# The opening stage of a two-layer transformer kernel: three modulation products given PSUM banks of their own and an earlier place, and five products added whose results nobody reads

## The chip, the cores and the metric

One Trainium2 chip, eight NeuronCores in two dies of four. All eight run the same program on their own data and exchange nothing, so a core is never held up by another. The metric is the device time of the slowest core, in microseconds (us); of several executions the median is taken. Each core has TensorE (PE, with its weight loads shown apart as PEld), VectorE (DVE), ScalarE (ACT), GpSimd (POOL), and SyncE (SP), which issues the loads.

## The reference

Two adaptive-layer-norm blocks, one after the other. What matters here is the head of the first one (`c` is the conditioning vector, 4 batches, width 128):

```python
mod = (_silu(L0_c) @ L0_wmod).reshape(L0_c.shape[0], 6, 1, -1)
sa, ca, ga, sb, cb, gb = (mod[:, k] for k in range(6))       # shortened
h = _layernorm(x, axis=-1) * (1 + ca) + sa
x = x + ga * _L0_attn_ref(h, ...)        # path attention: q, k, v, conv, silu, cos/sin, a triangular solve
h = _layernorm(x, axis=-1) * (1 + cb) + sb
x = x + gb * _L0_ffn_ref(h, ...)
mod = (_silu(L1_c) @ L1_wmod).reshape(L1_c.shape[0], 6, 1, -1)
...
```

So there are two layers with six modulation rows each. The first attention needs only `sa` and `ca` of layer 0 to begin; the other rows are used much later.

## The kernel before

Each core holds one batch (512 tokens in four tiles of 128) and computes half of the second layer's output. The program is a row of blocks (`start`, `sweep`, `path_attention`, `project_out0`, `feed_forward`, `full_attention`, `feed_forward`, `store`). **Between two blocks stands a barrier: no engine begins the next block until all have ended the one before.** Inside a block each engine runs its own list in the order in which it is written, and the lists meet only at semaphores.

`start` is the block in question. Its names:

- `modulation(k)`, L350: one 384-column product, half a layer's six rows: k = 0 and 1 are layer 0, k = 2 and 3 are layer 1. All four write the PSUM bank `pm`; so product k waits for `mod_copied`, the count of copies that ScalarE has made out of `pm` (`copy_mod(k)`, L428). Only k = 0 is needed in this block (by VectorE's layer norm).
- `project` (L361), `widen` (L367) and `values` (L374): the projections of `hT`, the transposed normalised input. `values(1)` waits for ScalarE to have read `values(0)` out of the bank `vp`.
- L405 transposes the head mask `quad`; ScalarE copies it to `expand`.
- L411 (eight small products) sums the squares of the direction vectors `keep_w` over each head; VectorE makes a reciprocal of them (L514, L515); L420 (eight products) spreads it over the head's rows; VectorE multiplies it into `keep_bw` (L521).
- The three later modulation products stand at the very end of TensorE's list, and their copies at the end of ScalarE's, between the two copies `keep_moved`.

`sweep` follows. Its first VectorE instructions are the products `prod` (L568), one for each of two groups of heads; TensorE's `dots` (L635) consume them, and VectorE's L577 reads the result. Every fp32 product shows as two matmul records in the trace. The PSUM tile `four` has four banks, by name `tp`, `lowp`, `q0`, `q1`.

Of the kernel before, what the change touches and what calls it, by code (L numbers as in the profile page):

```python
# [29 lines left out]
LAYERS = 2  # L30
# [6 lines left out]
NG = H0 // HG  # L37
# [137 lines left out]
class Names:  # L175
# [11 lines left out]
    def sem(self, name):  # L187
        return self.ctx.enter_context(self.nc.semaphore(f"{self.stage}_{name}"))
# [56 lines left out]
def start(nc, a, keep):  # L245

    with ExitStack() as ctx:
        m = Names(nc, ctx, "start")
        cond, cond_act = m.sb("cond", [P, LAYERS]), m.sb("cond_act", [P, LAYERS])
        cond_wide = m.sb("cond_wide", [P, LAYERS, P])  # L250
        wmod = m.sb("wmod", [P, LAYERS, 6 * D])
# [7 lines left out]
        hT = m.sb("hT", [P, T])  # L259
# [9 lines left out]
        pm, wide0, wide1, vp = (m.ps(n, [P, 512]) for n in ("pm", "wide0", "wide1", "vp"))  # L269
        four = m.ps("four", [P, TT, 512])  # L270
        tp, lowp, q0, q1 = (four[:, k, :] for k in range(TT))
        wide, qb = [wide0, wide1], [q0, q1]
        sem = m.sem
        wmod_in = [sem(f"wmod_in{k}") for k in range(3)]
        cond_in, x_in, ident_in, table_in, proj_in, same_in = (sem(n) for n in (
            "cond_in", "x_in", "ident_in", "table_in", "proj_in", "same_in"))
        cond_ready, wide_ready, mod_done, mod_copied, angle_steps, theta_ready, tables_ready = (sem(n) for n in (
            "cond_ready", "wide_ready", "mod_done", "mod_copied", "angle_steps", "theta_ready", "tables_ready"))
# [8 lines left out]
        MODS = 3 * D  # L287

        with nc.Block() as block:
# [58 lines left out]
            @block.tensor  # L348
            def _(pe):
                def modulation(k):  # L350
                    layer, half = k // 2, k % 2
                    if k:
                        pe.wait_ge(wmod_in[min(k, 2)], 16)
                        pe.wait_ge(mod_copied, k)
                    nc.tensor.matmul(pm[:, 0:MODS], cond_wide[:, layer, :], wmod[:, layer, half * MODS:(half + 1) * MODS],
                                     start=True, stop=True).then_inc(mod_done, 1)

                def project(n, j, k):
                    if k >= 2:
                        pe.wait_ge(q_read, k - 1)  # L360
                    nc.tensor.matmul(qb[k % 2][:], w["qkvb"][:, n, j * P:(j + 1) * P], hT[:], start=True, stop=True)\  # L361
                        .then_inc(q_done, 1)

                def widen(n):
                    if n >= 2:
                        pe.wait_ge(conv_ready, n - 1)
                    nc.tensor.matmul(wide[n % 2][:], w["w2T"][:, CONV[n] * P:(CONV[n] + 1) * P], low[:],  # L367
                                     start=True, stop=True).then_inc(wide_done, 1)

                def values(half):  # L370
                    if half:
                        pe.wait_ge(v_read, 1)
                    for t in range(2):
                        ins = nc.tensor.matmul(vp[:, t * 2 * P:(t + 1) * 2 * P], hT[:, (2 * half + t) * P:(2 * half + t + 1) * P],  # L374
                                               w["qkvb"][:, 2, :], start=True, stop=True)
                    ins.then_inc(v_done, 1)

                pe.wait_ge(wmod_in[0], 16)
                pe.wait_ge(wide_ready, 1)
                modulation(0)  # L380
                pe.wait_ge(ident_in, 16)
                pe.wait_ge(h_ready, 1)
                for t in range(TT):
                    ins = nc.tensor.transpose(tp[:, t * P:(t + 1) * P], h[:, t, :], keep["ident"][:])
                ins.then_inc(hT_done, 1)
                pe.wait_ge(proj_in, 16 * 5)
                pe.wait_ge(hT_ready, 1)
                nc.tensor.matmul(lowp[0:LOWR, :], w["w1T"][:], hT[:], start=True, stop=True).then_inc(low_done, 1)
                project(0, 0, 0)
                project(0, 1, 1)  # L390
                pe.wait_ge(low_ready, 1)
                widen(0)
                widen(1)
                project(1, 0, 2)
                project(1, 1, 3)
                widen(2)
                project(3, 0, 4)
                project(3, 1, 5)
                widen(3)
                values(0)  # L400
                values(1)
                pe.wait_ge(same_in, 16)
                pe.wait_ge(keep["placed"], NG + 1)
                for g in range(NG):
                    ins = nc.tensor.transpose(tp[:, g * P:(g + 1) * P], quad[:, g, :, :].rearrange("p b h -> p (b h)"), keep["ident"][:])  # L405
                ins.then_inc(expand_done, 1)
                pe.wait_ge(conv_ready, 3)
                pe.wait_ge(sq_ready, NG)
                for b in range(TT):
                    for g in range(NG):  # L410
                        ins = nc.tensor.matmul(wide[0][b * NG * HG:(b + 1) * NG * HG, 0:P], quad[:, g, b, :],  # L411
                                               sq[:, g, b * P:(b + 1) * P], start=(g == 0), stop=(g == NG - 1))
                ins.then_inc(norm_done, 1)
                pe.wait_ge(inverse_ready, 1)
                pe.wait_ge(expand_ready, 1)
                pe.wait_ge(q_read, 3 * NG)
                for g in range(NG):
                    for b in range(TT):
                        rows = slice(b * NG * HG, (b + 1) * NG * HG)
                        ins = nc.tensor.matmul(four[:, b, g * P:(g + 1) * P], expand[rows, g, :], squares[rows, :],  # L420
                                               start=True, stop=True)
                    ins.then_inc(norm_done, 1)
                for k in range(1, 2 * LAYERS):
                    modulation(k)

            @block.scalar
            def _(act):
                def copy_mod(k):  # L428
                    act.wait_ge(mod_done, k + 1)
                    nc.scalar.copy(keep["mod"][:, k // 2, k % 2 * 3:k % 2 * 3 + 3, :].rearrange("p a b -> p (a b)"),  # L430
                                   pm[:, 0:MODS]).then_inc(mod_copied, 1)

                act.wait_ge(cond_in, 16)
                nc.scalar.activation(cond_act[:], cond[:], ACT.Silu).then_inc(cond_ready, 1)
# [21 lines left out]
                for half in range(2):  # L456
                    act.wait_ge(v_done, half + 1)
                    nc.scalar.copy(keep["v"][:, 2 * half:2 * half + 2, :, :].rearrange("p t g f -> p (t g f)"), vp[:])\
                        .then_inc(v_read, 1)
                act.wait_ge(expand_done, 1)  # L460
                nc.scalar.copy(expand[:].rearrange("p g f -> p (g f)"), tp[:, 0:NG * P]).then_inc(expand_ready, 1)
                for g in range(NG):
# [1 line left out]
                    nc.scalar.activation(sq[:, g, :], keep["w"][g][:].rearrange("p i c -> p (i c)"), ACT.Square).then_inc(sq_ready, 1)  # L464
                act.wait_ge(h_ready, 1)
                act.wait_ge(q_read, 2 * NG)
                for k in range(2 * LAYERS):
                    copy_mod(k)
                    if k < NG:

                        nc.scalar.copy(keep["moved"][k][:], keep["k"][k][:])

            @block.vector
            def _(vec):
# [1009 lines left out]
```

## Time and profile before

| | |
|---|---|
| time, median of 3 runs | 434.24 us (433.49 to 445.04) |
| the profiled execution's own time | 434.68 us |
| its span on the slowest core (core 5) | 432.9 us |
| spans of the eight cores | 427.8 to 432.9 us |
| PE busy | 351.0 us, 81% |
| DVE busy | 337.9 us, 78% |
| ACT busy | 186.3 us, 43% |
| POOL busy | 145.9 us, 34% |

The span goes from a core's first to its last instruction; the time has some 1.8 us more. TensorE's clock has two levels, 1.2 and 2.4 GHz; the profile writes the granted clock as 0.50 or 1.00 of full speed, and a mean of the two over a stretch that has both. On core 5 the mean over the span is 0.897. At the very beginning of the program, until the first change of level is recorded, the profile writes 1.00 whatever the clock is.

### The profile page before, as it was taken

The page shows a single profiled execution, that of the slowest core. Times are in us where ns is not written, and L with a number is a line of the kernel's source. Part 1 is how long each engine was busy: PE and PEld are TensorE (multiplying, and loading weights), DVE is VectorE, ACT ScalarE, POOL GpSimd, SP SyncE. Part 2 cuts the span into 40 slices and gives each one's busy share as a digit, 9 for nine tenths or more (in the row PEclk, how much of TensorE's full clock was granted, in tenths as well). Part 3 has the DMA queues.
Part 4 walks back from the last instruction along what each step waited for, and adds up shares of the span by engine and source line. Part 5 has one row for each costly group of instructions (what it writes and reads, how often), then busy time and mean ns, then how long its engine had stood idle before and what let it go on. Part 6 is the DMA issues. An engine that isn't in the chain of part 4 may idle for free. (4 is left out here: it accounts for less than half of the span.)

```text
span 432.9 us, 7868 instructions; the slowest of 8 cores (427.8 to 432.9 us)
## 1 busy us (share of the span) xinstructions
PE 351.0 (81%) x2804; PEld 199.4 (46%) x2804; DVE 337.9 (78%) x779; ACT 186.3 (43%) x539; POOL 145.9 (34%) x174
## 2 busy tenths in 40 slices
PE   1675776775699898999999999658769989998775
PEld 0223344342565555555555455434535445555533
DVE  4687399999887978988888988768945777767584
ACT  1274100003366666676877766013012466565121
POOL 7990256661568646463233640010010000000000
PEclk9995599998855899999999999978698999999959
DMA  6920000000000000000000000000000000000000
GB/s 172 299 87 0 3 0 0 0 2 0 2 2 2 3 2 3 2 3 2 2 2 4 0 2 2 2 1 0 2 1 1 0 2 0 2 0 2 1 2 12
DMA packets 3754, 6.69 MB, mean 15 GB/s; under 512 B 1611, under 2 KB 2635, under 8 KB 3499
## 3 DMA queue, kind: packets, MB, share of 16 engines
q1 hardware_dynamic: 3603, 5.92, 4.5%
q8 instruction: 23, 0.38, 0.4%
q0 software_dynamic: 112, 0.26, 0.3%
q14 instruction: 16, 0.13, 0.1%
HBM read 6.05 MB, written 0.13 MB: 14 GB/s over the span
## 5 line engine op out<-in xcount | busy, mean ns | idle before, releaser
L798 PE MATMUL path_s<-keep_z,path_bdq 64*64 64x8 f32 (+62 forms) x504 | 78.6, 426 | 5.9 <-ACT keep_prob L874 5.7
L790 PE MATMUL path_z<-keep_z,path_bdh 64*64 64x8 f32 (+61 forms) x496 | 72.3, 417 | 3.8 <-DVE path_bdq L746 3.8
L874 ACT ACTIVATE keep_prob<-path_s,path_nmax 128x8 f32<-128x8 f32 (+42 forms) x128 | 61.0, 478 | 23.8 <-DVE path_nmax L889 22.6
L741 DVE COPY keep_probT<-path_t 128x128 f32<-128x128 f32 (+3 forms) x128 | 56.5, 482 | 13.8 <-PE path_t L808 13.8
L889 DVE TENSOR_REDUCE path_nmax<-path_s 128x1 f32<-128x8 f32 (+42 forms) x128 | 54.8, 428 | 4.4
L808 PE MATMUL path_t<-keep_ident,keep_prob 128*128 128x128 f32 x320 | 53.6, 300 | 0.7 <-DVE keep_probT L741 0.7
L862 ACT COPY keep_z<-path_z 128x8 f32<-128x8 f32 (+61 forms) x124 | 43.1, 369 | 24.8 <-PE path_z L790 23.2
L746 POOL TENSOR_TENSOR path_bdh<-keep_seen,keep_same 128x256 f32<-128x256 f32 x31 | 26.6, 859 | 70.3 <-PE path_s L798 60.5
L808 PEld LDWEIGHTS path_t<-keep_ident,keep_prob 128*128 128x128 f32 x320 | 35.5, 148 | 24.2 <-ACT keep_prob L874 12.5
L635 PE MATMUL sweep_v<-keep_probT,keep_same 128*128 128x512 f32 (+7 forms) x64 | 28.4, 571 | 18.6 <-DVE keep_probT L568 18.6
L790 PEld LDWEIGHTS path_z<-keep_z,path_bdh 64*64 64x64 f32 x496 | 31.1, 154 | 26.7 <-issue 15.2
L798 PEld LDWEIGHTS path_s<-keep_z,path_bdq 64*64 64x64 f32 x504 | 30.1, 153 | 12.2 <-ACT keep_prob L874 11.1
L1293 ACT ACTIVATE att_prob<-att_s,att_nmax 128x512 f32<-128x512 f32 x32 | 21.7, 683 | 19.8 <-DVE att_nmax L1344 19.8
L618 POOL TENSOR_TENSOR sweep_kprod<-keep_moved,keep_w 128x64 f32<-128x64 f32 (+6 forms) x14 | 18.9, 1348 | 33.0 <-DVE keep_moved L590 16.8
L1312 POOL COPY att_wide<-att_rinv 128x256 f32<-128x256 f32 x8 | 3.2, 400 | 73.9 <-DVE att_rinv L1348 73.9
L746 POOL TENSOR_TENSOR path_bdq<-keep_seen,keep_same 128x256 f32<-128x256 f32 x31 | 27.1, 875 | 0.0
L605 ACT COPY keep_z<-keep_moved 128x512 f32<-128x512 f32 x4 | 4.1, 1138 | 51.0 <-DVE keep_moved L590 51.0
L825 PE MATMUL path_o<-keep_probT,keep_v 128*32 128x128 f32 (+3 forms) x640 | 24.8, 289 | 0.3 <-DVE keep_probT L741 0.3
L874 ACT ACTIVATION_READ_ACCUMULATOR keep_prob<-path_s,path_nmax 128x1 f32 x128 | 24.9, 195 | 0.0
L635 PEld LDWEIGHTS sweep_v<-keep_probT,keep_same 128*128 128x128 f32 x64 | 11.0, 206 | 26.9 <-DVE keep_probT L568 21.3
L887 DVE COPY path_s<-keep_lg 128x8 f32<-128x8 f32 x128 | 20.5, 161 | 3.1 <-PE path_s L798 2.2
L1344 DVE TENSOR_REDUCE att_nmax<-att_s 128x2 f32<-128x1024 f32 x16 | 19.5, 1221 | 4.3 <-PE att_s L1208 4.2
(234 smaller groups left out, 646.0 us busy)
## 6 DMA issues: line engine op xcount, KB each, us to landing
keep_wqkvT<-in_wqkvT SPq DMA_DIRECT2D x1, 1536.0 KB
keep_wg<-in_wg SPq DMA_DIRECT2D x1, 704.0 KB
start_qkvb<-in_qkvb SPq DMA_DIRECT2D x1, 512.0 KB, 6.2
keep_b_v<-in_b_v SPq DMA_DIRECT2D x1, 512.0 KB
keep_woT<-in_woT SPq DMA_DIRECT2D x1, 512.0 KB
start_wmod<-in_wmod SPq DMA_DIRECT2D x2, 192.0 KB, 6.2
start_wmod<-in_wmod SPq DMA_DIRECT2D x1, 384.0 KB, 6.7
keep_wd<-in_wd SPq DMA_DIRECT2D x1, 352.0 KB
```

What stands on the lines that cost most here:

```text
L635: ins = nc.tensor.matmul(ps_v[g][:, lo:c0 + BANK, :].rearrange("p c n -> p (c n)"), keep["same"][:], prod[g][:, lo:c0 + BANK, :].rearrange ...
L741: nc.vector.tensor_copy(probT[r][kb % 2][:, 0:j, i % BCH, :], ps_t[n % 2][:, 0:j * P].rearrange("p (j f) -> p j f", f=P))\
L746: return eng.tensor_tensor(dst[:].rearrange("p c (h d) -> p c h d", d=HD), src[:, :, k * BCH:(k + 1) * BCH].rearrange("p d c -> p c d").un ...
L790: ins = nc.tensor.matmul(ps_z[n % 2][rows, 0:C * i], bdh[r][i // BCH % 2][rows, i % BCH, :], now[rows, :], start=True, stop=True)
L798: ins = nc.tensor.matmul(ps_s[n % 3][rows, 0:C * i], bdq[r][i // BCH % 2][heads, i % BCH, :], now[heads, :], start=True, stop=True)
L808: ins = nc.tensor.transpose(ps_t[n % 2][:, j * P:(j + 1) * P], prob[r][i % BCH][:, j * P:(j + 1) * P], keep["ident"][:])
L825: ins = nc.tensor.matmul(ps_o[q0:q0 + QH * HD, (r * OCH + at) * QH * C:(r * OCH + at + BCH) * QH * C] .rearrange("p (c f) -> p c f", c=BCH ...
L862: nc.scalar.copy(z[r][(i + 1) % 2][:, 0:C * i], ps_z[n % 2][:, 0:C * i]).then_inc(z_copied, 1)
L874: nc.scalar.activation(prob[r][i % BCH][:, 0:size(i)], ps_s[n % 3][:, 0:size(i)], ACT.Exp, bias=nmax[:, col:col + 1], accum_out=rsum[:, co ...
L887: nc.vector.tensor_copy(ps_s[n % 3][:, C * i:size(i)], lg[r][:, C * i:size(i)]).then_inc(own_in, 1)
L889: nc.vector.tensor_reduce(nmax[:, col:col + 1], ps_s[n % 3][:, 0:size(i)], AX_X, ALU.max, negate=True).then_inc(max_done, 1)
L1293: nc.scalar.activation(prob[n % 2][k][:], ps_s[n % 2][:, k, :], ACT.Exp, bias=nmax[:, n, k:k + 1], accum_out=rsum[:, n, k:k + 1]).then_inc ...
```

## The change

`modulation(k)` for k = 1, 2, 3 gets the banks `lowp`, `wide1` and `q0` in place of the shared `pm`, and loses its wait for the copy before it. The three products move up to where TensorE has ended `values(0)`; the second of them now waits for the fourth convolution to be read out of `wide1`, the third for the projections to be read out of `q0`. ScalarE copies products 1 and 3 right behind the first value copy, and products 0 and 2 behind the squares; L420 (L432 in the changed file), which writes `lowp` and `q0`, waits for the first two copies. Besides, five products are added whose results nobody reads: a second copy of `modulation(0)`'s product into `q1` right behind it, and four calls of `busy`, a 512-column product of the identity matrix with `hT`: one ahead of `values(1)`, one behind the transposes of `quad`, and two into `vp` at the end of TensorE's list.

```diff
+        mod_bank = [pm, lowp, wide1, q0]
@@ TensorE
                     if k:
                         pe.wait_ge(wmod_in[min(k, 2)], 16)
-                        pe.wait_ge(mod_copied, k)
-                    nc.tensor.matmul(pm[:, 0:MODS], cond_wide[:, layer, :], ...
+                    nc.tensor.matmul(mod_bank[k][:, 0:MODS], cond_wide[:, layer, :], ...
+                def busy(bank):
+                    nc.tensor.matmul(bank, keep["ident"][:], hT[:], start=True, stop=True)
                 modulation(0)
+                nc.tensor.matmul(q1[:, 0:MODS], cond_wide[:, 0, :], wmod[:, 0, 0:MODS], start=True, stop=True)
...
                 values(0)
+                modulation(1)
+                pe.wait_ge(conv_ready, 4)
+                modulation(2)
+                pe.wait_ge(q_read, 3 * NG)
+                modulation(3)
+                busy(q1)
                 values(1)
...
                 ins.then_inc(expand_done, 1)
-                pe.wait_ge(conv_ready, 3)
+                busy(q1)
                 pe.wait_ge(sq_ready, NG)
...
-                pe.wait_ge(q_read, 3 * NG)
+                pe.wait_ge(mod_copied, 2)
...
-                for k in range(1, 2 * LAYERS):
-                    modulation(k)
+                pe.wait_ge(v_read, 2)
+                busy(vp[:])
+                busy(vp[:])
@@ ScalarE
                     nc.scalar.copy(keep["v"]...(half)..., vp[:])
+                    if half == 0:
+                        copy_mod(1)
+                        copy_mod(3)
...
-                for k in range(2 * LAYERS):
-                    copy_mod(k)
-                    if k < NG:
-                        nc.scalar.copy(keep["moved"][k][:], keep["k"][k][:])
+                copy_mod(0)
+                copy_mod(2)
+                for g in range(NG):
+                    nc.scalar.copy(keep["moved"][g][:], keep["k"][g][:])
```

TensorE's list from the value products to the end of `start`, before:

```order
L374 MATMUL start_vp<-start_qkvb,start_hT 128x256 x4
L405 MATMUL start_four<-keep_ident,start_quad 128x128 x2
L411 MATMUL start_wide<-start_sq,start_quad 32x128 x8
L420 MATMUL start_four<-start_squares,start_expand 128x128 x8
L355 MATMUL start_pm<-start_wmod,start_cond_wide 128x384 x3
L289 UNCONDITIONAL_BRANCH
```

And the same stretch of the changed kernel (L381 is `busy`; L417, L423 and L432 are L405, L411 and L420 of before):

```order
L374 MATMUL start_vp<-start_qkvb,start_hT 128x256 x2
L355 MATMUL start_four<-start_wmod,start_cond_wide 128x384
L355 MATMUL start_wide<-start_wmod,start_cond_wide 128x384
L355 MATMUL start_four<-start_wmod,start_cond_wide 128x384
L381 MATMUL start_four<-start_hT,keep_ident 128x512
L374 MATMUL start_vp<-start_qkvb,start_hT 128x256 x2
L417 MATMUL start_four<-keep_ident,start_quad 128x128 x2
L381 MATMUL start_four<-start_hT,keep_ident 128x512
L423 MATMUL start_wide<-start_sq,start_quad 32x128 x8
L432 MATMUL start_four<-start_squares,start_expand 128x128 x8
L381 MATMUL start_vp<-start_hT,keep_ident 128x512 x2
L290 UNCONDITIONAL_BRANCH
```

The three modulation products (L355) left the end for the place between the two pairs of value products, and four `busy` products stand around them.

ScalarE's list over the same stretch, before:

```order
L458 COPY keep_v<-start_vp 128x512 [waits start_v_done] x2
L461 COPY start_expand<-start_four 128x256 [waits start_expand_done]
L464 ACTIVATE start_sq<-keep_w 128x512 [waits start_w_raw] x2
L430 COPY keep_mod<-start_pm 128x384 [waits start_mod_done,start_q_read,start_h_ready]
L471 COPY keep_moved<-keep_k 128x512
L430 COPY keep_mod<-start_pm 128x384 [waits start_mod_done]
L471 COPY keep_moved<-keep_k 128x512
L430 COPY keep_mod<-start_pm 128x384 [waits start_mod_done] x2
L289 UNCONDITIONAL_BRANCH
```

And of the changed kernel:

```order
L471 COPY keep_v<-start_vp 128x512 [waits start_v_done]
L443 COPY keep_mod<-start_four 128x384 [waits start_mod_done] x2
L471 COPY keep_v<-start_vp 128x512 [waits start_v_done]
L477 COPY start_expand<-start_four 128x256 [waits start_expand_done]
L480 ACTIVATE start_sq<-keep_w 128x512 [waits start_w_raw] x2
L443 COPY keep_mod<-start_pm 128x384 [waits start_mod_done,start_q_read,start_h_ready]
L443 COPY keep_mod<-start_wide 128x384 [waits start_mod_done]
L487 COPY keep_moved<-keep_k 128x512 x2
L290 UNCONDITIONAL_BRANCH
```

Two of the four copies now stand between the value copies, and none stands behind the `keep_moved` copies.

## Rows read from the trace of the kernel before

**Rows 1.** Cores: span and mean granted clock of the slowest.

```profile
core 5: 432.9 us, clock 0.897
```

**Rows 2.** Timeline, core 5, 20 to 45 us: start, duration, engine, instruction [idle before].

```profile
22.35 1.98 PE L361 MATMUL start_four<-start_hT,start_qkvb 128*128 128x512 f32 x4
...
28.28 1.13 PE L374 MATMUL start_vp<-start_qkvb,start_hT 128*128 128x256 f32 x4
...
29.96 0.75 DVE L498 SCALAR_TENSOR_TENSOR start_cv<-start_wide,start_conv,start_cv 128x510 f32<-128x510 f32 x1
...
33.90 0.56 ACT L458 COPY keep_v<-start_vp 128x512 f32<-128x512 f32 x1
...
34.51 2.07 PE L374 MATMUL start_vp<-start_qkvb,start_hT 128*128 128x256 f32 x4 [5.10 <-ACT keep_v L458]
...
36.64 1.09 DVE L506 TENSOR_TENSOR keep_w<-start_wraw,start_part 128x512 f32<-128x512 f32 x1
...
37.36 1.16 ACT L464 ACTIVATE start_sq<-keep_w 128x512 f32<-128x512 f32 x2
...
38.67 1.11 PE L411 MATMUL start_wide<-start_sq,start_quad 128*32 128x128 f32 x16 [1.66 <-ACT start_sq L464]
...
41.18 1.24 PE L420 MATMUL start_four<-start_squares,start_expand 32*128 32x128 f32 x16 [1.40 <-DVE start_squares L515]
...
42.48 1.28 DVE L521 TENSOR_TENSOR keep_bw<-keep_bw,start_four 128x512 f32<-128x512 f32 x2 [1.36 <-PE start_four L420]
```

**Rows 3.** Timeline, core 5, 44 to 60 us.

```profile
46.94 1.62 PE L355 MATMUL start_pm<-start_wmod,start_cond_wide 128*128 128x384 f32 x2 [0.66 <-ACT keep_mod L430]
48.59 0.48 ACT L430 COPY keep_mod<-start_pm 128x384 f32<-128x384 f32 x1 [1.80 <-PE start_pm L355]
...
49.38 1.71 DVE L568 TENSOR_TENSOR keep_probT<-keep_seen,keep_bw 128x576 f32<-128x576 f32 x2 [5.61 <-PEq L289]
...
50.44 2.47 PE L635 MATMUL sweep_v<-keep_probT,keep_same 128*128 128x64 f32 x4 [1.89 <-DVE keep_probT L568]
...
52.95 0.76 DVE L577 TENSOR_TENSOR keep_probT<-sweep_v,keep_w 128x576 f32<-128x576 f32 x1 [1.86 <-PE sweep_v L635]
...
55.43 1.35 PE L635 MATMUL sweep_v<-keep_probT,keep_same 128*128 128x128 f32 x4 [0.32 <-DVE keep_probT L568]
```

**Rows 4.** Stretches of 1 us, core 5: busy time by engine, granted clock, DMA.

```profile
33.00:34.00 1.00, 0.00 (x0) 0.00 (x0) 1.00 (x2) 1.00 (x3) 0.19 (x1) 0.90 0.00 0
...
54.00:55.00 1.00, 1.00 (x4) 0.38 (x2) 1.00 (x3) 0.00 (x0) 0.28 (x1) 0.86 0.00 0
```

**Rows 5.** Timeline, core 5, the first 20 us: TensorE.

```profile
13.31 1.09 PE L384 MATMUL start_four<-keep_ident,start_h 128*128 128x128 f32 x4 [3.68 <-DVE start_h L241]
...
16.98 3.54 PE L361 MATMUL start_four<-start_hT,start_qkvb 128*128 128x512 f32 x4
```

**Rows 6.** Loads: line, count, KB each, us from issue to landing.

```profile
start_wmod<-in_wmod SPq DMA_DIRECT2D x1, 384.0 KB, 6.7
```

**Rows 7.** Longer stretches of core 5, columns as in rows 4 (PE, PEld, DVE, ACT, POOL).

```profile
20.00:30.00 10.00, 9.41 (x21) 3.28 (x20) 8.04 (x12) 6.37 (x9) 8.97 (x15) 1.00 0.40 157
29.40:33.80 4.40, 0.01 (x1) 0.00 (x0) 2.10 (x4) 4.37 (x7) 3.61 (x7) 1.00 0.00 0
41.20:44.10 2.90, 2.79 (x18) 1.42 (x18) 1.28 (x2) 0.07 (x1) 0.00 (x0) 0.50 0.01 3
50.90:54.30 3.40, 3.40 (x8) 1.97 (x9) 1.54 (x4) 0.00 (x0) 0.64 (x2) 0.50 0.02 5
...
56.00:60.00 4.00, 2.57 (x10) 1.28 (x8) 4.00 (x10) 0.00 (x0) 1.83 (x4) 1.00 0.00 0
...
102.10:105.50 3.40, 1.14 (x3) 0.66 (x4) 3.37 (x3) 2.07 (x2) 1.12 (x1) 1.00 0.00 0
```

**Rows 8.** The last 24 us, on core 5 and on core 7.

```profile
407.40:431.20 23.80, 17.72 (x56) 9.20 (x56) 16.49 (x52) 5.34 (x11) 0.98 (x2) 0.71 0.00 1
...
407.40:431.20 23.80, 10.53 (x42) 5.69 (x42) 14.34 (x42) 3.91 (x7) 0.00 (x0) 0.91 0.02 7
```

More of the change, by code:

```diff
@@ L353, in modulation @@
                         pe.wait_ge(wmod_in[min(k, 2)], 16)
-                        pe.wait_ge(mod_copied, k)
-                    nc.tensor.matmul(pm[:, 0:MODS], cond_wide[:, layer, :], wmod[:, layer, half * MODS:(half + 1) * MODS],
+                    nc.tensor.matmul(mod_bank[k][:, 0:MODS], cond_wide[:, layer, :], wmod[:, layer, half * MODS:(half + 1) * MODS],
                                      start=True, stop=True).then_inc(mod_done, 1)
@@ L430, in copy_mod @@
                     nc.scalar.copy(keep["mod"][:, k // 2, k % 2 * 3:k % 2 * 3 + 3, :].rearrange("p a b -> p (a b)"),
-                                   pm[:, 0:MODS]).then_inc(mod_copied, 1)
+                                   mod_bank[k][:, 0:MODS]).then_inc(mod_copied, 1)
                 act.wait_ge(cond_in, 16)
```

## The prediction

> **What bounds the kernel now.** I read the cores first: the same program takes 427.8 us on the fastest and 432.9 us on the slowest, core 5 [rows 1], and the time is the slowest one's. Over the whole span TensorE and VectorE are both busy four fifths, which says nothing about this change; it lies in the first 50 us, so the rest of the reading is the timeline there. It shows two things.
>
> First, the end of `start`. VectorE ends its last work in the block at 42.48 + 1.28 = 43.76 us [rows 2]. Then, behind the last product that anybody waits for in the block (L420), come three turns of product and copy through one bank: 1.62 us of TensorE, 0.48 us of ScalarE and the hand-overs, until ScalarE's last copy ends at 48.59 + 0.48 = 49.07. The sweep's first VectorE instruction starts at 49.38 [rows 3], 0.31 us later: that is the barrier. VectorE stood idle for 5.61 us, and with the exception of the three products nothing was left to do. This is a serial tail on the path.
>
> Second, the clock. Between `values(0)` and `values(1)` TensorE pauses from 29.4 to 34.5 us [rows 2], at full clock still until about 33.8 (0.90 in the microsecond from 33 to 34), then at half, and full speed comes back only in the microsecond from 54 to 55 [rows 4]. What half costs: two 512-column products take 3.54 us at half [rows 5] and 1.98 at full, `values` 2.07 and 1.13 [rows 2], so the factor is 0.55. (The profile's 1.00 ahead of 20 us is unknown, not full: the 3.54 us of rows 5 are those of half.) Under half lie L411, L420, the three modulation products, and the sweep's first `dots` with 2.47 us, where the next ones, of more columns, take 1.35 [rows 3].
>
> **The change part by part.**
>
> *The second copy of modulation(0).* One more 384-column product of 1.62 us at half [rows 3], in the 3.68 us for which TensorE waits, up to 13.31, for the input of the transposes [rows 5]. It fits, and what is queued behind it waits for that input anyway: 0. Bounds: 0, and a gain of 2 us in rival D.
>
> *Modulation 1 to 3 and the first `busy`, in the pause.* At full clock three products of 0.9 and one of 1.0 us. The second waits for the fourth convolution (29.96 + 0.75 = 30.7 [rows 2]), so they end about 33.5, before `values(1)` can start: that waits for ScalarE's copy, which ends at 34.46 [rows 2]. Queued behind the new wait is only `values(1)`. Cost 0. The weights they wait for are among the first loads that SyncE issues and landed 6.7 us after their issue [rows 6], long before 29 us. In return the pause shrinks from 5.1 to about 1 us.
>
> *ScalarE's queue.* Copies 1 and 3 (0.48 each) follow the first value copy, 34.46 to 35.4. The second value copy has its input at 35.6 at full clock (36.6 before), so it is not pushed. The second square cannot start before VectorE's L506 ends at 36.64 + 1.09 = 37.73 and takes 0.58; it ended at 38.52 and could end at 38.31 [rows 2]. I take 0.15 us gained; bounds 0 and 0.2. Copies 0 and 2 and the two `keep_moved` copies end by 41 us, under VectorE's and TensorE's work.
>
> *L411 and L420.* From the start of L411 (38.67 before, now 38.5): 1.11 us at half, 0.61 at 0.55 of it; then 1.40 us for VectorE's two instructions and the hand-overs (from 39.78 to 41.18 [rows 2]), which no clock changes. L420 starts at 40.5. It takes 1.24 at half or 0.68 at full. Neither product's full duration is in the trace: bounds are the factor 0.55 and no gain at all, since they are many small ones. I take 0.55, from the nearest rows.
>
> *The tail.* Gone from behind L420 are the three turns. In their place stand two `busy` products, 1.98 us at full or 3.54 at half, and nobody but the barrier waits for them; under them lies VectorE's L521, 1.28 us. So they and not VectorE end the block: at 40.5 + 0.68 + 1.98 = 43.2 at full, and at 40.5 + 1.24 + 3.54 = 45.3 at half. Add 0.31 of the barrier and compare with 49.38: 5.9 us gained or 3.8.
>
> *The sweep's start.* From its first VectorE instruction to L577 there are 3.57 us, of which the `dots` hold 2.5; at full 1.35 [rows 3]: 1.15 us gained if the clock is full, 0 if not. From there on VectorE's own work sets the pace (4.00 us busy in the 4 from 56 to 60 [rows 7]), so no more comes of TensorE's speed.
>
> *Which clock?* The pause before `values(1)` is gone, but another one stays: from the end of the second `busy` (37.1) to L420 (40.5) TensorE has only L411's 0.6 us. Rows on both sides: with 0.01 us of work in 4.4 us the clock fell; with 1.14 us between 102.1 and 105.5 it fell too, at 105.5; with 9.41 us in 10 it held [rows 7]. 0.6 us in 3.4 is the side on which it falls, but dense work stands right before and right behind it, and the cores met their clock changes at different points of the same pause. So I expect it to fall on some cores and executions, at about L420, and to hold on others, and the slowest core to be one on which it fell. It comes back after work without a pause: at 54.3, when TensorE had worked all the 3.4 us from 50.9; but it had not come back after 2.79 us of work in the 2.9 from 41.2 [rows 7]. L420 and the two `busy` products are such work. If it comes back at about 44.0, the closing products have done 2.25 of their 3.54 us, the rest takes 0.36 x 1.98 = 0.7: the block ends at 44.7, the sweep starts at 45.0 (4.4 gained) and its first `dots` run at full (1.15).
>
> **The sum.** 4.4 + 1.15 = 5.55 us for the likeliest case, 5.9 + 1.15 = 7.05 if the clock holds, 3.8 + 0 if it falls and stays. Against the profiled execution 434.68 - 5.5 = 429.2; the median of the runs is 0.44 below that execution, which gives **428.7 us**.
>
> **The rivals.**
>
> A, *the clock holds through*: 434.2 - 7.0 = 427.2. For it: the dense work on both sides. Against it: the 3.4 us with 0.6 of work, and eight cores of which the slowest counts.
>
> B, *the busy products don't do what they are there for*: the clock falls at L420 and is still at half in the sweep. 434.2 - 3.8 = 430.4. For it: L420 with its narrow products and the modulation products behind it did not bring it back before, for all their 2.79 us in 2.9 [rows 7]. Then only the removed tail is gained, and the two closing products give back 3.54 - 1.28, or 2.3 us, of that.
>
> C, *slower*: the clock falls once more or for longer in a later stage of the slowest core, since every later stage now begins at another time. Its place is the last feed-forward: core 5 ran it with a mean clock of 0.71 and core 7 with 0.91 [rows 8]; such stretches and their like make the 5.1 us between the two. It is slower than before from the point at which later stretches cost more than the 5.5 us gained, beyond what the slowest core already pays: a whole second spread. It would give 435 to 437. Against it: the slowest core already has the longest half-clock stretches.
>
> D, *the first rise comes earlier*: the added product ahead of 13.3 us lets full speed begin before the projections, which run at half until 20 us [rows 5]. That shortens the projections by up to 1.6 us and more of the like, of which ScalarE's queue passes on at most 2: 434.2 - 7.0 - 2.0 = 425.2. Against it: between that product and the transposes TensorE still waits 2 us.
>
> E, *a level below full*: eight cores with denser products are held at a lower level between the two. In this trace no stretch shows it: 9.41 us of dense products in 10 were granted 1.00 [rows 7]. At 0.81 of full the closing products take 2.4 in place of 1.98 and L411 and L420 0.3 more: 0.8 us less gain, 429.5. The Trainium skill, "TensorE: Matmul & The Clock Gate", Part 1, states such a rule: dense products on three or more cores of a die lower the whole die to 13/16 of the full clock. By that rule the change would work against itself; the row speaks against the rule here.
>
> **How the numbers follow.** The case of 428.7 has 0.44, A 0.25, B 0.22, D 0.05, C 0.03, E 0.01. The range takes in the first, A and B with 0.8 us on either side for the unknown sizes of L411 and L420 and for the spread of the runs: 426.2 to 431.6. A measurement of this kernel tells about 2%, 8.7 us, from no change. Only D comes near to that: faster by over 2% 0.04, slower 0.01, within 0.95.
>
> **What would show it.** In the changed profile: no TensorE pause over 2 us between 29 and 37 us and a granted clock of 1.00 there on every core; ScalarE's last copy of `start` by 41 us; VectorE's L568 (L584 there) at 43.5 to 45.6 in place of 49.38, and TensorE's closing `busy` products, not VectorE, ending last before it; 2.4 us from there to L577 (L593) where the clock is full, 3.6 where it is half. I am wrong if the clock falls already before `values(1)`, if the sweep starts after 46 us, or if the spread between cores grows beyond the 5.1 us of before and takes the gain.

## The result, and the profile after

The changed kernel took 429.97 us in the median, the kernel before 434.56 us beside it on the same chip: ratio 0.9898, with a 95% interval of 0.9868 to 0.9928, so 4.4 us less (3.1 to 5.7). In some executions of every kernel two or more neighbouring cores run at a lower mean clock and 10 to 30 us longer, and the ratios leave such executions out. The forecast was 428.7 us, range 426.2 to 431.6.

The cores of the profiled execution (429.4 us), where before they went from 427.8 to 432.9 us [rows 1]; the columns are the core's span and its mean granted clock:

```profile
core 5: 427.6 us, clock 0.920
core 6: 427.2 us, clock 0.900
core 7: 423.8 us, clock 0.931
```

Core 5 is the slowest again. Its timeline from the value products on, TensorE first, answers to [rows 2] and [rows 3]:

```profile
29.59 1.13 PE L374 MATMUL start_vp<-start_qkvb,start_hT 128*128 128x256 f32 x4
30.56 0.81 PE L355 MATMUL start_four<-start_wmod,start_cond_wide 128*128 128x384 f32 x2
32.08 0.91 PE L355 MATMUL start_wide<-start_wmod,start_cond_wide 128*128 128x384 f32 x2 [0.71 <-DVE start_cv L514]
...
33.47 1.02 PE L381 MATMUL start_four<-start_hT,keep_ident 128*128 128x512 f32 x2
35.82 1.13 PE L374 MATMUL start_vp<-start_qkvb,start_hT 128*128 128x256 f32 x4 [1.33 <-ACT keep_v L471]
...
37.01 1.02 PE L381 MATMUL start_four<-start_hT,keep_ident 128*128 128x512 f32 x2
39.74 0.67 PE L423 MATMUL start_wide<-start_sq,start_quad 128*32 128x128 f32 x16 [1.71 <-ACT start_sq L480]
41.84 1.03 PE L432 MATMUL start_four<-start_squares,start_expand 32*128 32x128 f32 x16 [1.43 <-DVE start_squares L531]
42.79 3.33 PE L381 MATMUL start_vp<-start_hT,keep_ident 128*128 128x512 f32 x4
47.49 1.32 PE L651 MATMUL sweep_v<-keep_probT,keep_same 128*128 128x64 f32 x4 [1.37 <-DVE keep_probT L584]
```

And VectorE of the same core:

```profile
42.91 1.28 DVE L537 TENSOR_TENSOR keep_bw<-keep_bw,start_four 128x512 f32<-128x512 f32 x2 [1.13 <-PE start_four L432]
46.42 1.72 DVE L584 TENSOR_TENSOR keep_probT<-keep_seen,keep_bw 128x576 f32<-128x576 f32 x2 [2.22 <-PEq L290]
48.85 0.76 DVE L593 TENSOR_TENSOR keep_probT<-sweep_v,keep_w 128x576 f32<-128x576 f32 x1 [0.71 <-PE sweep_v L651]
```

Read them from the top. The wait of 5.10 us ahead of `values(1)` is down to 1.33, and `values(1)` takes 1.13 us in place of 2.07: the clock is up. The tail of three turns is gone: behind L432 (L420 before) only the two closing `busy` products stand. They take 3.33 us and end at 46.12, when VectorE's L537 has been done for 1.9 us; VectorE idles 2.22 us at the barrier, released by TensorE's queue, and the sweep begins at 46.42. It began at 49.38 before [rows 3], although this execution had its first product 1.0 us later (9.00 against 7.98 us). The sweep's first `dots` (L651) run at full, 1.32 us for 2.47.

Core 6 is the other kind. The same places there, TensorE and VectorE:

```profile
39.02 1.24 PE L432 MATMUL start_four<-start_squares,start_expand 32*128 32x128 f32 x16 [1.43 <-DVE start_squares L531]
40.19 3.78 PE L381 MATMUL start_vp<-start_hT,keep_ident 128*128 128x512 f32 x4
45.34 2.47 PE L651 MATMUL sweep_v<-keep_probT,keep_same 128*128 128x64 f32 x4 [1.37 <-DVE keep_probT L584]
...
40.33 1.28 DVE L537 TENSOR_TENSOR keep_bw<-keep_bw,start_four 128x512 f32<-128x512 f32 x2 [1.36 <-PE start_four L432]
44.27 1.72 DVE L584 TENSOR_TENSOR keep_probT<-keep_seen,keep_bw 128x576 f32<-128x576 f32 x2 [2.65 <-PEq L290]
47.85 0.76 DVE L593 TENSOR_TENSOR keep_probT<-sweep_v,keep_w 128x576 f32<-128x576 f32 x1 [1.87 <-PE sweep_v L651]
```

L432 at half (1.24), the closing products at half to their end (3.78), the `dots` at half (2.47). The granted clock (third column from the right) tells it for core 5 in the stretch ahead of L432 and in two single microseconds, in the columns of [rows 4]:

```profile
37.90:41.80 3.90, 0.80 (x17) 0.40 (x16) 3.54 (x6) 2.89 (x6) 0.00 (x0) 1.00 0.00 0
42.00:43.00 1.00, 1.00 (x17) 0.78 (x18) 0.09 (x1) 0.00 (x0) 0.00 (x0) 0.56 0.00 0
45.00:46.00 1.00, 1.00 (x2) 0.00 (x0) 0.00 (x0) 0.00 (x0) 0.00 (x0) 0.74 0.00 0
```

Here the clock falls just after L432 has begun and returns at 45.5, 2.7 us into the closing products. It fell ahead of L432's end on all eight cores; it returned before the sweep on cores 0, 2, 3, 5 and 7 and stayed at half for 10 to 14 us on cores 1, 4 and 6. From 38 to 50 us, core 5 and then core 6:

```profile
38.00:50.00 12.00, 7.50 (x48) 3.90 (x48) 7.63 (x12) 2.79 (x6) 2.18 (x4) 0.86 0.01 3
...
38.00:50.00 12.00, 9.61 (x30) 4.91 (x31) 6.10 (x10) 0.66 (x2) 2.56 (x5) 0.52 0.01 3
```

Core 5 by stages, `values(0)` to the sweep, then the sweep, the path stage and the rest. Before:

```profile
28.28:49.38 21.10, 10.79 (x49) 5.44 (x48) 10.78 (x17) 10.88 (x19) 4.50 (x12) 0.63 0.00 0
49.38:112.99 63.61, 44.37 (x172) 27.48 (x172) 60.02 (x78) 4.16 (x5) 32.12 (x31) 0.93 0.00 1
112.99:280.03 167.04, 154.71 (x1964) 89.68 (x1964) 144.01 (x423) 109.76 (x381) 78.21 (x87) 0.91 0.01 2
280.03:432.90 152.87, 125.31 (x592) 71.57 (x592) 104.60 (x230) 53.54 (x124) 6.80 (x14) 0.89 0.01 2
```

After:

```profile
29.59:46.42 16.83, 11.36 (x57) 5.66 (x56) 10.76 (x17) 10.70 (x19) 4.38 (x12) 0.90 0.00 0
46.42:108.84 62.42, 42.48 (x172) 25.91 (x172) 59.91 (x78) 4.18 (x5) 32.13 (x31) 0.97 0.00 1
108.84:274.78 165.94, 153.68 (x1964) 89.30 (x1964) 143.84 (x423) 109.18 (x381) 78.20 (x87) 0.92 0.01 2
274.78:427.60 152.82, 125.24 (x592) 71.53 (x592) 104.61 (x230) 53.54 (x124) 6.80 (x14) 0.89 0.01 2
```

The first stage gives 4.27 us, the sweep 1.19, the path stage 1.10, the rest 0.05; the later start takes 1.31 back. That makes the 5.3 us between the two spans. The 1.10 us of the path stage can't be put down to the edit by this: its instructions are the same, VectorE's busy time moves by 0.17, and the mean clock by 0.01. That they nearly cancel the later start is luck.

### The profile page after: what moved, and what is told of

It is laid out like the page before. It is cut to its first block and busy times, and to the rows that moved or that the text cites. A ratio compares the mean times of both kernels' runs of the same rounds, so it can differ in the third digit from the quotient of the medians.

```text
span 427.6 us, 7886 instructions; the slowest of 8 cores (423.8 to 427.6 us)
## 1 busy us (share of the span) xinstructions
PE 350.1 (82%) x2814; PEld 198.2 (46%) x2814; DVE 337.6 (79%) x779; ACT 185.5 (43%) x539; POOL 146.0 (34%) x174
## 5 line engine op out<-in xcount | busy, mean ns | idle before, releaser
L806 PE MATMUL path_z<-keep_z,path_bdh 64*64 64x8 f32 (+61 forms) x496 | 71.2, 411 | 3.8 <-DVE path_bdq L762 3.8
L651 PE MATMUL sweep_v<-keep_probT,keep_same 128*128 128x512 f32 (+7 forms) x64 | 27.6, 555 | 18.8 <-DVE keep_probT L584 18.8
L806 PEld LDWEIGHTS path_z<-keep_z,path_bdh 64*64 64x64 f32 x496 | 30.4, 152 | 26.2 <-issue 15.3
L814 PEld LDWEIGHTS path_s<-keep_z,path_bdq 64*64 64x64 f32 x504 | 29.2, 150 | 12.3 <-ACT keep_prob L890 11.1
L651 PEld LDWEIGHTS sweep_v<-keep_probT,keep_same 128*128 128x128 f32 x64 | 10.6, 198 | 27.6 <-DVE keep_probT L584 22.0
```

The source lines that it names most:

```text
L651: ins = nc.tensor.matmul(ps_v[g][:, lo:c0 + BANK, :].rearrange("p c n -> p (c n)"), keep["same"][:], prod[g][:, lo:c0 + BANK, :].rearrange ...
L806: ins = nc.tensor.matmul(ps_z[n % 2][rows, 0:C * i], bdh[r][i // BCH % 2][rows, i % BCH, :], now[rows, :], start=True, stop=True)
L814: ins = nc.tensor.matmul(ps_s[n % 3][rows, 0:C * i], bdq[r][i // BCH % 2][heads, i % BCH, :], now[heads, :], start=True, stop=True)
```

## The experiments

The theory: the moved products bring the gain (the tail behind L420), while the added products bring little, because the clock falls in the gap between L423 and L432 anyway and the two closing ones then end the block themselves. The rival: the clock carries a good part of the gain, so the added products are worth their place. All kernels do the whole computation.

Two numbers are compared. One is the ratio to the kernel before, with its interval. The other is the mean span of the cores, without the pairs of neighbouring cores (0 and 1, 2 and 3, and so on) in which both had a mean clock under 0.89; other such limits move a mean by up to 0.2 us. Kernels that did not run beside each other are compared through the kernel before, whose three means agree within 0.3 us. Beside them stand, from each kernel's trace, means over its eight cores: from the start of `values(0)` to the start of L521 (*pause*), from there to the sweep's first read of `dots`, L577 (*turn*), and the start of L577 itself (by the names of before). Where two traces of one kernel were kept, both are given.

| kernel | pause | turn | L577 at | mean span, +- its error | ratio (95%) |
|---|---|---|---|---|---|
| before, three groups of runs | 14.24 | 10.47 | 52.8 | 430.2 +- 0.1, 429.9 +- 0.1, 430.0 +- 0.2 | 1 |
| changed | 13.55, again 13.56 | 6.51, again 6.02 | 48.0, again 47.3 | 426.4 +- 0.3, again 425.6 +- 0.3 | 0.9898 (0.9868 to 0.9928) |
| moved alone | 14.15, again 14.23 | 5.18, again 5.19 | 46.8, again 46.9 | 424.5 +- 0.2, again 425.2 +- 0.2 | 0.9875 (0.9831 to 0.9918), again 0.9902 (0.9882 to 0.9923) |
| busy alone | 13.54 | 10.48 | 52.3 | 429.6 +- 0.2 | 1.0027 (0.9983 to 1.0071) |
| no closing | 13.73 | 5.19 | 46.3 | 424.2 +- 0.2 | 0.9899 (0.9829 to 0.9968) |
| gap filled, no closing | 13.27 | 5.17 | 45.5 | 423.9 +- 0.3 | 0.9869 (0.9848 to 0.9890) |
| gap filled, one closing | 13.20, again 13.19 | 4.10, again 4.25 | 44.8, again 44.8 | 422.1 +- 0.3, again 421.5 +- 0.3 | 0.9834 (0.9816 to 0.9853), again 0.9824 (0.9755 to 0.9892) |
| the same without the first added product | 13.16 | 4.15 | 44.6 | 422.1 +- 0.2 | 0.9803 (0.9757 to 0.9849) |
| and without the one ahead of `values(1)` | 13.25 | 4.15 | 45.0 | 422.5 +- 0.3 | 0.9854 (0.9758 to 0.9951) |
| four closing | 13.68 | 8.40 | 49.5 | 426.3 +- 0.2 | 0.9956 (0.9925 to 0.9987) |

**x1, the changed kernel again**, no edit.

> The changed kernel once more, as the measure for the others beside it. Both theories: 429 to 430.5 us, 4 to 5.5 us less than the kernel before. In the trace of every core the clock falls between the squares' product and L432, as it did on eight of eight cores.

Only one of its executions (430.07 us) could be used for a ratio, too few for an interval; the mean span was 425.6. It serves as the measure for the three beside it. In its trace the clock fell again ahead of L432's end on all eight cores, but it was back before the sweep on seven of them, and only core 4 ran its `dots` at half. So the turn is 6.02 us here where the first trace has 6.51.

**x2, the moved products alone.**

```diff
-                nc.tensor.matmul(q1[:, 0:MODS], cond_wide[:, 0, :], wmod[:, 0, 0:MODS], ...)
...
                 modulation(3)
-                busy(q1)
...
                 ins.then_inc(expand_done, 1)
-                busy(q1)
...
-                pe.wait_ge(v_read, 2)
-                busy(vp[:])
-                busy(vp[:])
```

> The three modulation products moved, none of the five added ones. Theory T (the tail is the gain): the block then ends with VectorE's L521 of before (43.7 us) and not with the closing products; the sweep begins 5.4 to 5.6 us earlier than before, at half clock, which costs 1.15 us against full: the same 4 to 5.5 us less than before as the whole change. Theory K (the added products hold the clock, and that is part of the gain): at least 1 us slower than the whole change, 3.5 us less than before or fewer.

Ratio 0.9875, mean span 424.5: at least all of the gain, without one added product. Its clock fell between 33 and 38 us on every core and came back between 48.5 and 52. Core 4, TensorE and then VectorE:

```profile
41.71 1.24 PE L429 MATMUL start_four<-start_squares,start_expand 32*128 32x128 f32 x16 [1.42 <-DVE start_squares L525]
45.69 2.48 PE L645 MATMUL sweep_v<-keep_probT,keep_same 128*128 128x64 f32 x4 [2.74 <-DVE keep_probT L578]
...
43.02 1.29 DVE L531 TENSOR_TENSOR keep_bw<-keep_bw,start_four 128x512 f32<-128x512 f32 x2 [1.36 <-PE start_four L429]
44.62 1.72 DVE L578 TENSOR_TENSOR keep_probT<-keep_seen,keep_bw 128x576 f32<-128x576 f32 x2 [0.32 <-PEq L290]
```

VectorE goes from L531 into the sweep with 0.32 us between, where core 6 of the changed kernel had 2.65. The difference is what the closing products cost at half clock; the prediction put it at 2.3.

**x3, the added products alone**, the modulation products left at the end.

```diff
                 values(0)
+                pe.wait_ge(q_read, 3 * NG)
+                for _ in range(4):
+                    busy(q1)
                 values(1)
```

(With the first added product and the `busy` behind the transposes of `quad` as in the change, and no closing ones.)

> The modulation products stay at the end with their copies, in one bank; added are the second product at the beginning, four busy ones in the pause (in place of the three modulation products and one busy one) and one behind the transposes; no closing ones. Theory T: 0 to 0.7 us less than before, since the squares' product alone runs faster (0.67 in place of 1.11 us) and the clock then falls. Theory K: 1.5 us less or more.

Ratio 1.0027, an interval across 1; by mean span, 429.6 against 430.2, 0.6 us less than before. The four products hold the clock over the pause (it fell at 39 to 42 us instead of 30 to 34), which buys 0.7 us ahead of L521. Then the tail runs as before. Core 4:

```profile
40.34 1.24 PE L428 MATMUL start_four<-start_squares,start_expand 32*128 32x128 f32 x16 [1.41 <-DVE start_squares L523]
41.50 1.65 PE L355 MATMUL start_pm<-start_wmod,start_cond_wide 128*128 128x384 f32 x2
...
46.09 1.62 PE L355 MATMUL start_pm<-start_wmod,start_cond_wide 128*128 128x384 f32 x2 [0.66 <-ACT keep_mod L438]
```

Three turns at half clock, 1.6 us each, and a turn of 10.48 us as before: the tail is what the block waits for, and the better clock ahead of it doesn't reach it.

**x4, the change without its two closing products.**

```diff
-                pe.wait_ge(v_read, 2)
-                busy(vp[:])
-                busy(vp[:])
```

> The change without its two closing busy products. In the changed kernel they run 3.1 to 3.8 us and end the block, 2.0 to 2.6 us after VectorE's last instruction. Theory T: the block ends 2 us earlier, the sweep's first dots run at half and give back 1.15: 0.9 us faster than the change. Theory K: the clock stays at half deeper into the sweep, whose dots are then late more than once, and the 2 us are given back in full or more: same as the change or slower.

Mean span 424.2, 1.4 below the changed kernel beside it (425.6); the ratio, 0.9899 with a width of 0.014, can't tell the two apart. The turn is 5.19 us on all eight cores, against 5.72 to 7.52 with the closing products.

**y1, the gap filled, no closing**: one more `busy` ahead of L423 and one behind it.

```diff
                 busy(q1)
+                busy(q1)
...
                 ins.then_inc(norm_done, 1)
+                busy(q1)
                 pe.wait_ge(inverse_ready, 1)
...
-                pe.wait_ge(v_read, 2)
-                busy(vp[:])
-                busy(vp[:])
```

> The change without its closing products, and one more busy product on either side of the squares' product, so that TensorE works for 2.7 of the 3.4 us in which it worked for 0.7 and the clock fell. If the clock is granted by what TensorE did (theory W): it holds on all cores up to L432, which takes 0.7 us in place of 1.0 to 1.24, and VectorE ends the block 0.5 us earlier than without the fill; the idle stretch from there to the sweep's dots (2.8 us) may still let it fall. Mean of the undisturbed cores 423.6 if it falls there, 422.5 if not; without the fill it was 424.2. If the fall has nothing to do with that gap (theory O): the clock falls at the same place, 424.2 again.

Ratio 0.9869. Core 5, TensorE:

```profile
40.02 0.73 PE L434 MATMUL start_four<-start_squares,start_expand 32*128 32x128 f32 x16 [0.37 <-DVE start_squares L530]
43.49 2.47 PE L650 MATMUL sweep_v<-keep_probT,keep_same 128*128 128x64 f32 x4 [2.74 <-DVE keep_probT L583]
```

L434 (L420 of before) is at full now, 0.73 us. But the 2.74 us ahead of the `dots` are empty, the clock falls at 43.0 us, and the `dots` take 2.47. Pause 13.27, turn 5.17: filling one gap moves the fall to the next one.

**y2 and z3, the gap filled and one closing product.** As y1, but

```diff
                 pe.wait_ge(v_read, 2)
                 busy(vp[:])
-                busy(vp[:])
```

> As the run with the filled gap, with one closing busy product (1.0 us at full clock, inside VectorE's 1.28 us of L537). Theory W: the clock holds through to the sweep on nearly all cores, its first dots take 1.3 us in place of 2.5, the sweep begins as early as without a closing product: mean of the undisturbed cores 422.5, 3 us less than the whole change. Theory O: the closing product runs at half (1.8 us), ends the block, 424.6.

> The filled kernel with one closing product once more: ratio 0.982 to 0.986 of the kernel before, as in its first run (0.9834).

426.59 us in the median, ratio 0.9834, and 0.9824 the second time: 7.2 us below before, and faster than the changed kernel by ratio (the interval of y2 doesn't meet the changed kernel's; that of z3, from few executions, does) and by mean span (422.1 and 421.5 against 426.4 and 425.6). Core 4, TensorE and then VectorE:

```profile
38.48 0.67 PE L424 MATMUL start_wide<-start_sq,start_quad 128*32 128x128 f32 x16 [0.86 <-ACT start_sq L481]
39.08 1.13 PE L381 MATMUL start_four<-start_hT,keep_ident 128*128 128x512 f32 x2
40.58 0.73 PE L434 MATMUL start_four<-start_squares,start_expand 32*128 32x128 f32 x16 [0.37 <-DVE start_squares L532]
41.23 1.13 PE L381 MATMUL start_vp<-start_hT,keep_ident 128*128 128x512 f32 x2
...
42.97 1.72 DVE L585 TENSOR_TENSOR keep_probT<-keep_seen,keep_bw 128x576 f32<-128x576 f32 x2 [0.32 <-PEq L290]
44.04 1.32 PE L652 MATMUL sweep_v<-keep_probT,keep_same 128*128 128x64 f32 x4 [1.68 <-DVE keep_probT L585]
```

And the stretch of that core ahead of L434:

```profile
36.80:40.60 3.80, 2.56 (x24) 0.72 (x22) 3.41 (x5) 2.71 (x6) 0.00 (x0) 1.00 0.00 0
```

The one closing product ends at 42.36, 0.3 us before VectorE's L538 does; the barrier costs 0.32 us and the `dots` are at full. In the stretch before L434 TensorE has 2.56 us of work in 3.8 where the changed kernel has 0.80 in 3.9, and the clock holds at 1.00; from 38 to 50 us it was 1.00 on seven of eight cores. In the trace of z3 it was on six: on cores 6 and 7 it fell at 43.5 and 43.8 us, and their `dots` took 2.14 and 2.21.

**y3, four closing products.**

```diff
                 busy(vp[:])
                 busy(vp[:])
+                busy(vp[:])
+                busy(vp[:])
```

> The change with four closing busy products in place of two. If they set the block's end, each of the two more costs 0.95 to 1.75 us: mean of the undisturbed cores 427.5 to 428.5 in place of 425.6, the sweep begins at 47 to 48 us, and its first dots are at full clock on all cores. If the block's end is set by something else, no change from 425.6.

By ratio, 0.9956, about 2.5 us above the changed kernel; the mean span, 426.3, lies no higher than the changed kernel's, and missed what was expected. The turn settles it: 8.40 us against 6.51, so the sweep starts later by what the products take. Core 1, one row of TensorE and one of VectorE:

```profile
42.20 5.02 PE L381 MATMUL start_vp<-start_hT,keep_ident 128*128 128x512 f32 x8
...
47.52 1.71 DVE L586 TENSOR_TENSOR keep_probT<-keep_seen,keep_bw 128x576 f32<-128x576 f32 x2 [3.91 <-DVEq L290]
```

The clock was back at full on all eight cores before the `dots`, at the price of 3.91 us in which VectorE had nothing to do. Why the mean span doesn't show all of it stays open; the clock in later stages moves single cores by more than that (below). So a difference of 1 us in mean span alone proves little here, and the turn is the firmer measure.

**y4, the moved products alone again**, as x2.

> The three modulation products moved and nothing added, once more beside the filled ones: mean of the undisturbed cores 424.5, as in its first run; the clock falls between 33 and 38 us and comes back at about 50.

Ratio 0.9902 (0.9882 to 0.9923), mean span 425.2; with x2 this is 0 to 2 us below the changed kernel by mean span, and no different from it by ratio.

**z1 and z2: y2 without the first added product, and then also without the `busy` ahead of `values(1)`.**

```diff
-                nc.tensor.matmul(q1[:, 0:MODS], cond_wide[:, 0, :], wmod[:, 0, 0:MODS], ...)
```

and for z2 besides

```diff
                 modulation(3)
-                busy(q1)
```

> The filled kernel with one closing product, without the added product at the very beginning. On the cores on which that product brought full clock at 10.7 us it was gone again at 14, before the projections. If it is idle work: the same as with it, ratio 0.983 to 0.985 of the kernel before. If it prepares the first rise: full clock comes up to 3.4 us later on some cores, 1 us slower or more.

> As the run without the first product, and without the busy product ahead of values(1) as well; the gap ahead of values(1) grows from 1.3 to 2.2 us. If the clock is granted by what TensorE did: with three modulation products in the pause it stays on some cores and falls on others, as it did from 33 to 38 us where only the modulation products were moved, so 1 to 2 us slower than the filled kernel. If the fillers near the squares' product are enough: the same time, ratio 0.983 to 0.985.

z1: ratio 0.9803 (0.9757 to 0.9849), mean span 422.1 +- 0.2, turn 4.15: the first product does nothing that can be measured. z2: ratio 0.9854 (0.9758 to 0.9951), mean span 422.5 +- 0.3; the clock held to the sweep on six cores and fell on two, at 35.6 and at 44.7 us. Between y2 and z2 this doesn't decide.

## Why the prediction was right, and which step missed

- **The tail, right.** The prediction read the three turns behind L420 as what ends the block and valued their going, with the closing products in their place, at 4.4 us; core 5 shows 4.27 (21.10 to 16.83). The moved products alone bring the whole gain (x2, y4); the added products alone bring none by ratio and 0.6 us by mean span (x3).
- **The closing products end the block, right.** VectorE waits 2.22 us for them on core 5 and 2.65 on core 6; without them the wait is 0.32.
- **The sweep's first `dots`, right where the clock was up:** 1.15 forecast, 1.19 measured for the sweep of core 5.
- **The clock, half missed.** The step read: "I expect it to fall on some cores and executions, at about L420, and to hold on others". In the profiled execution it held on none: it fell on all eight. So rival A's condition, 0.25 of the chance, was met on no core. Right was the place of the fall, and that it could return during the closing products (on five cores). They took 3.33 us on core 5, where 2.25 + 0.7 = 2.95 had been put down. On the three others it stayed at half into the sweep, which is rival B: core 6 gained 3.4 us from `values(0)` to L577 (24.67 to 21.25), where B had 3.8. The slowest core was one of the likeliest case, but core 6 was only 0.4 us behind it. That 429.97 lies between the forecast (428.7) and B (430.4) fits this mixture and the larger price of the closing products. It isn't shown to come of them: the three executions that count went from 429.4 to 430.25 us, and those of the kernel before from 433.49 to 434.88.
- **One sign of being wrong came up.** "I am wrong if [...] the sweep starts after 46 us", and on core 5 it started at 46.42. The block had begun later there, `values(0)` at 29.59 for 28.28; without these 1.31 us it is 45.11. The seven others started it between 44.27 and 45.65, and the mean over the cores went from 49.24 to 45.16. The bound of 46 us was worked out from core 5 alone, and the start of `values(0)` differs by 3 us and more between the cores of one trace.
- **Rival A's price, borne out by a kernel that meets its condition.** y2 holds the clock through the gap on all cores, and to the `dots` on seven of eight, and gains 7.2 us; A had 7.05. The agreement is partly chance, as y2 has another number of added products.
- **The estimates of sizes.** The range was given as 0.8 us on either side of A and B, which makes 426.4 to 431.2; the stated 426.2 to 431.6 is a little wider, and the result lies in both. L411 at full was put at 0.61 us and took 0.67; L420 at full at 0.68 and took 0.73 (y1, y2).
- **What was weighed too lightly.** The prediction called a fall "the busy products don't do what they are there for" and priced it, but it did not put the change beside the change without them. The table does: ahead of L521 they buy 0.6 us (14.15 to 13.55), behind it they cost 1.3 (5.18 to 6.51), or 0.8 by the second traces (5.19 to 6.02). The net loss is 0.2 to 0.7 us by these means and about 1 by mean span; the ratios don't tell the two kernels apart.
- **D and C** did not come. The first product did bring full clock early on one core, but not for long (below). The slowest core's last stages took 152.82 us after 152.87, so nothing was given back there. The two rows on which C rests [rows 8] cover the same 23.8 us and not the same work, 56 matmul records on core 5 and 42 on core 7, so their clocks of 0.71 and 0.91 don't compare one stage.
- **E** did not come in this block: ahead of 318 us the granted clock is at 0.50 or 1.00 on every core of every trace. But the level between exists. In the trace of x1 it is 0.81 from 330 to 410 us on all four cores of one die, and in that of z1 on cores 2 and 3 alone (the last rows of this document). The Trainium skill, "TensorE: Matmul & The Clock Gate", Part 1, has dense products on three or more cores of a die lower the whole die to 13/16. The level agrees, and so does the die in x1. In z1 it does not: cores 0 and 1 of the same die were at 1.00 and 0.96 over the same stretch. And eleven of the thirteen traces have no such level, with the same products in these stages on all eight cores; the measurement decides. The prediction's row of 10 us, from 20 to 30 us, lies where no trace has the level, so it spoke for the opening block and not for the whole kernel.

What stays open: what decides when the clock returns, with the same instructions on all cores. The traces order the cores by one thing. On cores 1, 4 and 6 the clock fell 0.4 to 1.1 us before L432 began, and TensorE did nothing in between; on the five others it fell 0.1 to 0.4 us after L432 had begun. In the trace of x1 it fell 1.1 us before on core 4, the one that stayed at half, and at most 0.3 us before on the seven others. In that of y3, the six cores on which it fell 0.5 to 1.1 us before were at half twice as long as the two on which it fell after. No run set this apart by an edit of its own, and one closing product without the filled gap was not run either.

## What to carry to other kernels

Before a barrier, move out of the last engine's tail everything that the next block doesn't need; here three products that each waited for a copy were worth about 5 us (4.7 and 5.7 by mean span) without any product added. Products added only to keep the clock paid here when they filled the gaps next to the work that was meant to run at full, the one behind the barrier too, and when they ended under another engine's work: one closing product ended 0.3 us ahead of VectorE and helped, two or four ended 2 to 5 us after it and took back what they gave. So price each such product at half clock as well, since that is the clock at which it runs if the plan fails.

## What the runs showed of the hardware

- **An early rise can be lost again.** On core 1 of the changed kernel the first added product was followed by full clock at 10.7 us: its transposes took 0.63 us where those of core 5 before took 1.09 [rows 5]. But at 14.1 it fell, and the first projections ran at half. Such an early rise stands on 12 of the 64 cores in the eight traces with that product and on none of the 40 in the five without it. It was lost by 15.3 us each time, and z1 without the product is no slower. Core 1:

```profile
14.00:15.00 1.00, 0.91 (x2) 0.16 (x2) 0.97 (x1) 0.00 (x0) 1.00 (x1) 0.56 0.71 163
15.00:17.00 2.00, 2.00 (x4) 0.60 (x3) 1.94 (x2) 0.57 (x1) 1.83 (x3) 0.50 1.00 236
```

- **Small products gain a little less from the full clock than wide ones:** the eight of L411 took 1.11 us at half and 0.67 at full, the eight of L420 1.24 and 0.73. That is 0.60 and 0.59 of the time at half, where the prediction had 0.55 from wider products.
- **The later clock moves a core by 3 us whatever the edit.** The 592 matmul records from `project_out0` to the end took 149.66 us on core 0 of the kernel before and 149.56 on core 0 of y3, at a mean clock of 0.92, and 152.82 on core 5 of the changed kernel, at 0.89, with the same 104.6 us of VectorE. Core 0 of the kernel before:

```profile
279.44:429.10 149.66, 119.28 (x592) 68.76 (x592) 104.62 (x230) 53.66 (x124) 6.80 (x14) 0.92 0.01 2
```

  With eight such cores, of which the slowest counts, an edit worth 1 us shows in the turn long before it shows in the time.
- **The clock has a third level, 0.81, in the last stages of some executions.** Core 0 of x1, then cores 1 and 2 of z1:

```profile
330.00:410.00 80.00, 76.81 (x389) 41.60 (x388) 49.80 (x84) 37.36 (x93) 3.20 (x8) 0.81 0.00 1
...
330.00:405.00 75.00, 65.05 (x397) 36.66 (x396) 53.13 (x105) 38.54 (x97) 4.18 (x10) 0.96 0.00 1
...
330.00:405.00 75.00, 71.82 (x381) 39.34 (x380) 46.45 (x77) 35.98 (x91) 3.20 (x8) 0.81 0.00 1
```

  It began at 318 to 324 us and lasted some 90 us at a stretch. The four cores of x1 that had it took 436.2 to 438.1 us, the four others 423.1 to 426.6; the two of z1 took 432.9 and 431.5, the six others 420.6 to 423.6. What sets it off is not shown, nor does any run tie it to the edit.
